# Attention and channel mix on one core: who makes the first batch's layernorm rows, and when the stacks are cleared

**Profile.** One profiled execution on the slowest core, in us unless ns is written; L12 is line 12 of the kernel. 1 busy time (PEld: TensorE's weight loads), 2 busy tenths in 40 slices (PEclk: granted clock), 3 DMA queues, 4 the chain that ended last, 5 costly groups with the idle time before them and its releaser, 6 DMA issues.

```text
span 1832.9 us, 39182 instructions
## 1 busy us (share of the span) xinstructions
PE 1715.6 (94%) x13568; PEld 1122.9 (61%) x13568; DVE 1406.4 (77%) x5195; ACT 1124.8 (61%) x1608; POOL 994.1 (54%) x1518
## 2 busy tenths in 40 slices
PE   4899999999999999999999999999999999999986
PEld 3556666666666666666666666666666666666644
DVE  4778788777888777887777878877878777788761
ACT  3466666666666666666666666666666666666642
POOL 6456555556555556545556655555655555655521
PEclk9899999999999999999999999999999999999986
DMA  4322233321233331233332223332123333123300
GB/s 132 83 53 53 71 93 94 94 78 48 68 89 94 93 90 49 63 79 94 94 94 59 60 71 94 93 94 72 48 69 94 94 93 85 49 67 82 82 13 24
DMA packets 68355, 139.70 MB, mean 76 GB/s; under 512 B 7744, under 2 KB 42688, under 8 KB 68160
## 3 DMA queue, kind: packets, MB, share of 16 engines
q1 hardware_dynamic: 65856, 136.15, 28.9%
q10 hardware_dynamic: 2304, 1.05, 0.2%
HBM read 18.61 MB, written 16.78 MB: 19 GB/s over the span
## 4 chain that ended last, share of the span: by engine, by line
PE 85%; DVE 8%; ACT 4%; POOL 1%; issue 1%; DMA 0%; POOLq 0%; ACTq 0%; DVEq 0%
PE bank L585 39%; PE attn L656 16%; PE top L617 13%; PE score L634 10%; DVE top L546 5%; ACT probs L452 4%; PE bank L699 3%; PE bank L681 2%; DVE split_b L482 1%; DVE split_a L478 1%; DVE maxes L546 1%; PE bank L714 1%; POOL rows L316 0%; DMA x_in<-x 0%; POOL q_stack L380 0%
## 5 line engine op out<-in xcount | busy, mean ns | idle before, releaser
L546 DVE CUSTOM_DVE_ANT_0 top<-top,causal 128x512 f32<-128x512 f32 (+3 forms) x2048 | 949.9, 521 | 370.6 <-PE top L617 368.4
L452 ACT ACTIVATE probs<-score 128x1024 f32<-128x1024 f32 x640 | 658.0, 1028 | 432.7 <-PE attn L656 266.9
L355 POOL TENSOR_SCALAR_AFFINE_SELECT probs<-probs 128x256 f32<-128x256 f32 (+1 forms) x896 | 415.2, 478 | 783.7 <-ACT probs L452 779.5
L617 PE MATMUL top<-k_stack,q_stack 63*128 63x512 f32 (+3 forms) x2048 | 358.9, 377 | 12.7 <-DVE maxes L546 7.1
L656 PE MATMUL attn<-probs,v_ones 128*17 128x512 f32 (+3 forms) x4096 | 355.1, 442 | 1.0 <-POOL probs L355 1.0
L634 PE MATMUL score<-q_stack,k_stack 64*128 64x512 f32 (+3 forms) x2048 | 287.8, 330 | 32.0 <-ACT probs L452 31.9
L617 PEld LDWEIGHTS top<-k_stack,q_stack 63*128 63x128 f32 x2048 | 181.6, 186 | 191.5 <-issue 93.5
L546 DVE DVE_READ_ACCUMULATOR2_ANT maxes<- 128x1 f32 x2048 | 289.4, 141 | 0.0
L634 PEld LDWEIGHTS score<-q_stack,k_stack 64*128 64x128 f32 x2048 | 181.3, 188 | 56.1 <-ACT probs L452 32.4
L656 PEld LDWEIGHTS attn<-probs,v_ones 128*17 128x17 f32 x4096 | 81.5, 96 | 137.0 <-issue 77.7
L585 PE MATMUL bank<-xs,w_q 128*128 128x512 f32 x384 | 109.6, 423 | 9.1 <-POOL xs L320 9.1
(11 more groups left out here) (77 smaller groups left out, 2053.3 us busy)
## 6 DMA issues: line engine op xcount, KB each, us to landing
q_stack<-split_a SPq DMA_DIRECT2D x192, 256.0 KB, 4.5
k_stack<-split_b SPq DMA_DIRECT2D x192, 256.0 KB, 6.2
x_in<-x SPq DMA_DIRECT2D x32, 512.0 KB, 3.7
out<-total SPq DMA_DIRECT2D x32, 512.0 KB, 2.9
q_stack<-shifts ACTq DMA_DIRECT2D x128, 8.0 KB
probs<-wq_t SPq DMA_DIRECT2D x1, 256.0 KB, 4.1
probs<-wk_t SPq DMA_DIRECT2D x1, 256.0 KB, 4.3
probs<-wv_t SPq DMA_DIRECT2D x1, 256.0 KB, 4.1
```

Source lines behind the costliest of these rows:

```text
L355: ins = nc.gpsimd.affine_select(out=view, in_=view, compare_op=ALU.is_ge, fill=0.0, base=0, pattern=[[0, view.shape[1]], [1, P]], channel_ ...
L452: nc.scalar.activation(probs[:, j % NPB, :, :], score[:, :, :], ACT.Exp).then_inc(exp_done, 1)
L546: ins = nc.vector.tensor_tensor_reduce(out=part, in0=part, in1=causal[:, SEQ - keys:SEQ], scale=1.0, scalar=LOWEST, op0=ALU.add, op1=ALU.m ...
L617: ins = nc.tensor.matmul(top[u][:, at:at + keys], qs[rows_of, at_pair, tile * P:(tile + 1) * P], ks[rows_of, at_pair, 0:keys], start=True, ...
```

**Old kernel.**

| | before |
|---|---|
| median of 3 runs | 1827.24 us (1826.17 to 1830.78) |
| profiled execution, its own time | 1834.64 us |
| span of its trace | 1832.9 us |
| TensorE (PE) busy | 1715.6 us, 94% |
| VectorE (DVE) busy | 1406.4 us, 77% |
| ScalarE (ACT) busy | 1124.8 us, 61% |
| GpSimd (POOL) busy | 994.1 us, 54% |
| mean granted TensorE clock | 0.983 |

**Computes.**

```python
xn = (x - mean(x)) / sqrt(var(x) + 1e-5)          # x: (32, 512, 256) f32
# attention: 16 heads of 16, causal
q, k, v = (einsum('hkd,bsd->bhsk', w, xn) for w in (q_w, k_w, v_w))
attn = softmax(where(causal, einsum('bhqk,bhsk->bhqs', q, k) / sqrt(16), -inf))
a = einsum('hdv,bhsv->bsd', o_w, einsum('bhqs,bhsk->bhqk', attn, v))
# channel mix
xp = xn shifted by one token, zero first
xr, xk = mu_r * xn + (1 - mu_r) * xp, mu_k * xn + (1 - mu_k) * xp
f = sigmoid(xr @ W_r.T) * (square(relu(xk @ W_k.T)) @ W_v.T)
out = x + a + f
```

**Modification.** Ahead of the loop GpSimd clears only k_stack[0], and that before the power -1/2. VectorE clears q_stack[0] before the statistics, and makes batch 0's rows after two of the seven weight splits; its clear of the accumulator attn comes after the splits. The second parity's stacks are cleared by VectorE in step 3 of the turn b = -1 instead of ahead of the loop.

```diff
 @block.gpsimd
+            nc.gpsimd.memset(k_stack[0][:, :, :].bitcast(f32), 0.0).then_inc(stacks_cleared[0], 1)
             work("rstd", 0, 0, 0)
-            for t in range(TILES):
-                work("rows", t, 0, 0)
-            nc.gpsimd.memset(q_stack[0][:, :, :].bitcast(f32), 0.0).then_inc(stacks_cleared[0], 1)
-            nc.gpsimd.memset(k_stack[0][:, :, :].bitcast(f32), 0.0).then_inc(stacks_cleared[0], 1)
             nc.gpsimd.memset(v_ones[0][:, :, :, :], 1.0).then_inc(v_cleared[0], 1)
             nc.gpsimd.memset(v_ones[1][:, :, :, :], 1.0).then_inc(v_cleared[1], 1)
             run(turn)
 @block.vector, in turn(b, parity), at the end of step j
+                    if b == -1 and j == 3:
+                        nc.vector.memset(q_stack[1][:, :, :].bitcast(f32), 0.0).then_inc(stacks_cleared[1], 1)
+                        nc.vector.memset(k_stack[1][:, :, :].bitcast(f32), 0.0).then_inc(stacks_cleared[1], 1)
 @block.vector, ahead of the loop
             nc.vector.memset(x_cols[:, :, 0:2], 0.0).then_inc(x_cols_cleared, 1)
+            nc.vector.memset(q_stack[0][:, :, :].bitcast(f32), 0.0).then_inc(stacks_cleared[0], 1)
             for t in range(TILES):
                 work("stats", t, 0, 0)
             for t in range(TILES):
                 work("moments", t, 0, 0)
             work("ln", 0, 0, 0)
-            nc.vector.memset(attn[:, :], 0.0).then_inc(attn_cleared, 1)
             for n, (name, w) in enumerate(weight.items()):
+                if n == 2:
+
+                    dve.wait_ge(rstd_ready, 1)
+                    for t in range(TILES):
+                        nc.vector.tensor_scalar(rows[:, t, :], x_in[0][:, t, :], neg_mean[:, t:t + 1], rstd[:, t:t + 1],
+                                                ALU.add, ALU.mult).then_inc(rows_ready, 1)
                 dve.wait_ge(weights_hi, n + 1)
                 nc.vector.scalar_tensor_tensor(w[:, 1, :, :], probs[:, n // 2, n % 2, :].rearrange("p (c d) -> p c d", c=CH),
                                                0.5 if name == "fv" else 1.0, w[:, 0, :, :].bitcast(f32),
                                                ALU.mult, ALU.subtract).then_inc(weights_split, 1)
-            nc.vector.memset(q_stack[1][:, :, :].bitcast(f32), 0.0).then_inc(stacks_cleared[1], 1)
-            nc.vector.memset(k_stack[1][:, :, :].bitcast(f32), 0.0).then_inc(stacks_cleared[1], 1)
+            nc.vector.memset(attn[:, :], 0.0).then_inc(attn_cleared, 1)
             dve.wait_ge(mus_in, 16)
             dve.wait_ge(consts_ready, 6)
             run(turn)
```

**Predicted.** TensorE bounds all after the start and should carry the lead through: subtraction 9.0 us earlier, less 0.3 for splits and 0.2 to 1 for late clears, about 8 us; 1819.2 us, range 1816.0 to 1823.5.

**Effect.** About level: a run takes 0.33% less time than it did.

| | before | after |
|---|---|---|
| median of 8 runs | 1829.57 us (1826.17 to 1831.05) | 1823.47 us (1819.44 to 1826.32) |
| ratio | | 0.9967, 95% interval 0.9955 to 0.9979 |
| span of the trace | 1832.9 us | 1821.8 us |
| mean granted TensorE clock of the traced execution | 0.983 | 0.986 |
| first query projection starts, in the trace | 24.34 us | 16.84 us |

The kernel became 6.1 us faster, with an interval of 3.8 to 8.2 us (1 - 0.9979 and 1 - 0.9955, times 1829.57).

What follows compares the result with a forecast made beforehand.

Steps and rivals of the forecast that it cites:

- the main mechanism: Before the first query projection: GpSimd's subtraction making xs stands 6.4 us behind clears; moving work starts it near 12.9, not 21.88.
- the price of the rows: Batch 0's four layernorm rows on VectorE: estimated 1.3 us in place of 4.25 on GpSimd, ending near 10.5, not 13.12.
- what they might cost in their new place: Second parity's two clears in the next turn: 8.5 us of VectorE against 8.36 us idle, so 0.2 to 1 us lost.
- such contention between the late clears and GpSimd's subtractions: Next turn: late clears slow subtractions, delaying maxima beyond the idle time; with lower clock nothing left, 1828 us; same 0.18.
- the weight splits beside it: Remaining weight splits on VectorE, running beside GpSimd's subtraction that makes xs, may cost it 0.3 us.
- The statistics: VectorE, start-up: clearing the query stack first, about 0.9 to 5.2, starts them some 0.4 us later than 4.75.

**Why the prediction was right on the main mechanism and wrong on the price of the rows.**

- **The main cause is the one forecast.** Clears of the stacks stood in the lists of GpSimd and VectorE ahead of what the first projection needs. On GpSimd the subtraction that makes the projection's operand xs started 6.4 us after its source was ready (21.88 against 15.52), behind clears. With the clears moved and the rows left on GpSimd, VectorE's first maxima, where the attention of the first batch begins there, started at 41.07 us. That is 6.15 of the 7.69 us that the whole change gained at that place (47.22 before, 39.53 after). The kernel took 0.9969 of the time before (0.9954 to 0.9985); with the whole change it was 0.9967.
- **The clears are two gains, not one.** With the second parity's clears put back ahead of VectorE's loop, 2.81 us of the 7.69 were gone, and the kernel took 1825.85 us in place of 1823.47. The prediction counted these two clears only by what they might cost in their new place (0.2 to 1 us); that they had to leave the old one for GpSimd's earlier start to count in full, it didn't say. In the new place they cost 0.1 us: the maxima came 0.63 us after their product started, 0.53 before.
- **The step that failed is the price of the rows.** The four rows on VectorE were put at 1.3 us, from the 0.68 us of a weight split; they took 2.98. The estimate of the operation itself was good: with GpSimd's clears of v_ones held behind the rows, four rows took 1.38 us, and the subtraction started at 13.00, where 12.9 had been forecast (smaller differences cancelled). What was missing is that VectorE's row operation waits for GpSimd's memset: the first row took 2.01 us, until the clears of v_ones had ended. The prediction looked for such contention between the late clears and GpSimd's subtractions, where there was none (the two subtractions beside the late clears took 2.49 us, as they did before without a clear beside them), and not between the rows and the clears that the change put right beside them.
- **The rows alone lost.** Moved to VectorE with all clears left in place, they waited among 9.13 us of clears and took 9.52 us, and the kernel was 0.22% slower (0.07 to 0.37%). That is the strongest case against reading the change as "VectorE makes the rows faster". GpSimd's 4.25 us, with which the 1.3 us were compared, may itself hold a wait: the four rows of the next batch took GpSimd 2.17 us (from 46.27 us, before the change), where no weight splits ran on VectorE. That was not tested.
- **That the trace came so near the forecast is partly luck.** The subtraction was forecast 9.0 us earlier and came 7.88 earlier (14.00 in place of 21.88; 12.9 forecast): the rows cost 1.7 us more, they began 0.7 us sooner than forecast (8.54 in place of about 9.27), and 0.1 us went around the transposes. The sooner beginning comes mostly from the power -1/2, which took 1.39 us in place of 1.97; this was not forecast, and why was not tried. Behind the subtraction 0.4 us went for the weight splits beside it (2.70 in place of 2.31; 0.3 forecast) and 0.1 for the late clears (0.2 to 1 forecast), and 0.3 came back between the start of the first projection and the first product, which nobody forecast. The sum is 7.7 us where about 8 were forecast. The statistics started 0.38 us later, as forecast (0.4).
- **From 8 us to 6.1.** About 8 us were forecast, 7.7 stood in the trace at 40 us, and 6.1 (3.8 to 8.2) came out of the medians. The last step is within the spread that goes with TensorE's granted clock. The same kernel before ran from 1825.88 to 1836.63 us in 25 runs, and its time follows the mean clock: four runs at 0.988 took 1828.25 to 1829.99, five at 0.985 took 1831.95 to 1832.87. Set against those of the 25 that ran at the same clock, the changed kernel is 7.5 us faster at 0.985, 7.7 at 0.986, 5.5 at 0.987, 7.4 at 0.988 and 6.9 at 0.990, in the mean of its seven runs there 6.8. So most of the 7.7 us reached the end. Ten runs with the clears moved and the rows left on GpSimd are 6.9 us faster by the same comparison: what VectorE's rows add at the end is not shown. The predicted 1819.2 us also hung on a median of three runs, 1827.24, where eight gave 1829.57; so the measured 1823.47 lies 4.3 us above it, at the very end of the range, with 2.3 us of that from the base.

The Trainium skill, "SBUF — State Buffer", section "Who interferes with whom", says that VectorE and GpSimd share a pair of SBUF ports as an exclusive lock, that a tensor_scalar on VectorE can enter a mode that takes the pair, and that whichever comes second is blocked for the whole of the other's instruction. The traces agree that the row was blocked: it started 0.07 us after GpSimd's memset and took 2.01 us, against 0.41 alone. They go further in one point: the row waited through two memsets, one behind the other, and not through one instruction only. The same section of the Trainium skill says that a VectorE instruction with two SBUF inputs contends with a GpSimd instruction that reads SBUF and not with one that only writes; the subtraction on GpSimd, 2.70 us beside weight splits and 2.31 us without, agrees with the first half. With those clears of v_ones held behind the rows, weight splits ran beside them and took 0.68 us as elsewhere, which agrees with the second.

**What to carry to other kernels.**

Read a start-up path engine by engine, by what stands ahead in each list: a clear that nobody needs yet can hold up one small operation on the path (here by 6.4 us), and a good place for it is a stretch where the same engine waits anyway. When work moves from GpSimd to VectorE, look at what GpSimd does at that moment: a memset freed to run beside it can hold the moved operation back longer than the move saves. Where a few microseconds of nearly two thousand are at stake, compare positions of the same operation in two traces, and times at equal granted clock, before trusting a difference of medians.

**What the runs showed of the hardware.**

- A VectorE tensor_scalar of 128x256 f32 from SBUF to SBUF takes 0.41 us by itself, but behind a GpSimd memset it doesn't finish before that has ended, and a memset that follows at once can keep it out too: 2.01 us behind the two clears of v_ones (8.47 to 10.40), 7.03 us behind two stack clears (8.73 to 15.68). It need not: the two rows that came next in that run took 1.17 us, each beside one clear only. Two memsets of 128x4096 f32 side by side took 3.47 us on VectorE and 3.51 on GpSimd; VectorE's took the same 3.47 us with none beside it.
- A VectorE memset of 128x4096 f32 costs 4.27 us from one to the next: 3.47 in its record and 0.80 of idle in front that nothing in the profile explains.
- The kernel's run-to-run spread goes with the granted clock: some 1.2 us of time for 0.001 of mean clock, over 25 runs of the kernel before (0.982 to 0.990). In the traces the low stretches lie ahead of 110 us and behind 1740 us; between them the clock was 1.00 in both.
